# Loads of the first stage asked for in the order of their use, x five tiles ahead, and two row tiles turned ahead of the first projections

### Which function is being tuned?

```python
xn = _layernorm(x, axis=-1)                      # (x - mean) / sqrt(var + 1e-5)
q = (xn @ Wq.T) -> [b, 32 heads, t, 32] * 32**-0.5
k = (xn @ Wk.T) -> [b, 32 heads, t, 32]
v = (xn @ Wv.T) -> [b, 16 heads, t, 64]
aw = softmax(q @ k.T);  aw = aw[:, :, 0] - lam * aw[:, :, 1]
attn = (rms-normed aw @ v) * g * (1 - LAMBDA_INIT) @ Wo.T
h = silu(xn @ w1.T * s1) * (xn @ w2.T * s2)
h = gelu(h @ h1.T * s);  h = gelu(h @ h2.T * s);  ffn = h @ w3.T * s
return x + attn + ffn
```

### What was edited?

The loads of Wv are asked for ahead of the constants that GpSimd makes. x is asked for five tiles ahead of the turned ones in place of three, and the sixth tile (j = 5) also waits for the second half of Wv. Wk waits for x tile 11 in place of tile 3, Wq for tile 15 in place of tile 7, and the w1/w2 tile for tile 19. TensorE turns two tiles ahead of the first projection in place of four, and two more turns follow the projections n = 0 and 1, so that the later turns of phase 0 fall at n = 5, 7, ..., 27 (before: 1, 3, ..., 23). Block 0 makes its v with the first half of Wv for all four tiles and then with the second. ScalarE copies a turned tile before it works on the statistics of the tile two further. Nothing of the arithmetic changes.

```diff
--- before.py
+++ after.py
@@ -620,7 +620,7 @@
     def block_groups(b):
         v = [("v", tt, dh) for tt in range(4) for dh in range(2)]
         if b == 0:
-            v[1], v[2] = v[2], v[1]
+            v = [("v", tt, dh) for dh in range(2) for tt in range(4)]
         k = [("k", g, 0) for g in range(8)]
         q = [("q", g, 0) for g in range(8)] if b < 4 else []
         return [(b, *x) for x in v], [(b, *x) for x in k + q]
@@ -663,7 +663,7 @@
 
     def turn_after(ph, n):
         if ph == 0:
-            return n in (*range(1, 24, 2), 40, 53, 66, 79)
+            return n in (0, 1, *range(5, 28, 2), 40, 53, 66, 79)
         every = len(phases[ph]) // 4
         return n % every == every // 2 - 1
 
@@ -680,6 +680,8 @@
         return out
 
     stat_at = stat_order()
+
+    FIRST, AHEAD = 2, 5
 
     def ring(k, of):
 
@@ -792,14 +794,14 @@
 
 
     def gpsimd_program(pool):
+        for n in range(2):
+            pool.dma_start(wbuf[n], wv_d[n]).then_inc(s_w[n], 16)
         pool.memset(identb, 0.0).then_inc(s_const, 1)
         pool.wait_ge(s_const, 1)
         pool.affine_select(out=identb, in_=identb, compare_op=OP.not_equal, fill=1.0, base=0,
                            pattern=[[-1, 128]], channel_multiplier=1).then_inc(s_const, 1)
         pool.wait_ge(s_const, 2)
         pool.memset(epsb, EPS).then_inc(s_const, 1)
-        for n in range(2):
-            pool.dma_start(wbuf[n], wv_d[n]).then_inc(s_w[n], 16)
         pool.wait_ge(s_const, 3)
         pool.memset(band, 0.0).then_inc(s_const, 1)
         pool.wait_ge(s_const, 4)
@@ -823,15 +825,16 @@
         pool.wait_ge(s_const, 13)
         pool.affine_select(out=ident_f, in_=ident_f, compare_op=OP.not_equal, fill=1.0, base=0,
                            pattern=[[-1, 128]], channel_multiplier=1).then_inc(s_const, 1)
-        pool.wait_ge(s_xt[3], 16)
+        pool.wait_ge(s_xt[3], 48)
         for n in range(2):
             pool.dma_start(wbuf[2 + n], wk_d[n]).then_inc(s_w[2 + n], 16)
-        pool.wait_ge(s_xt[3], 32)
+        pool.wait_ge(s_xt[3], 64)
         for half in range(2):
             pool.dma_start(bufX[:, 4096 * half:4096 * (half + 1)], wq_d[half]).then_inc(s_wq[half], 16)
         pool.dma_start(scl, sc_d).then_inc(s_cdma[0], 16)
         pool.dma_start(g128, g_d).then_inc(s_cdma[1], 16)
         pool.dma_start(lvs, lv_d).then_inc(s_cdma[2], 16)
+        pool.wait_ge(s_xt[3], 80)
         for k in range(16):
             fetch_wait(pool, 4 + k)
             slot, _ = ring(4 + k, 5)
@@ -853,6 +856,8 @@
         slot, _ = ring(j, 4)
         if j >= 4:
             sp.wait_ge(s_norm, j - 3)
+        if j == 5:
+            sp.wait_ge(s_w[1], 16)
         sp.dma_start(xt[slot], x_d[128 * j:128 * (j + 1), :]).then_inc(s_xt[slot], 16)
 
     def wait_scratch(e):
@@ -929,12 +934,9 @@
         return sorted(out, key=lambda x: x[0])
 
     def sync_program(sp):
-        for j in range(3):
+        for j in range(AHEAD + FIRST):
             load_x(sp, j)
-        turned = 0
-        while turned < 4:
-            load_x(sp, turned + 3)
-            turned += 1
+        turned = FIRST
         for ph in range(NPH):
             for n, (b, kind, a, dh) in enumerate(phases[ph]):
                 i = proj_at[ph] + n + 1
@@ -960,7 +962,7 @@
                                     :, :, 512 * b:512 * (b + 1)]
                             sp.dma_start(dst, src).then_inc(s_stg[slot], 16)
                 if turn_after(ph, n) and turned < 32:
-                    load_x(sp, turned + 3)
+                    load_x(sp, turned + AHEAD)
                     turned += 1
         wait_scratch(sp)
         load_q(sp, 0)
@@ -1130,9 +1132,9 @@
         t.then_inc(s_val, 1)
 
     def tensor_program(pe):
-        for j in range(4):
+        for j in range(FIRST):
             turn_pe(pe, j)
-        turned = 4
+        turned = FIRST
         for ph in range(NPH):
             for n, (b, kind, a, dh) in enumerate(phases[ph]):
                 blk = block(b).rearrange("p (c t) -> p c t", c=8)
@@ -1240,10 +1242,10 @@
     def scalar_program(act):
         rstd_act(act, 0)
         rstd_act(act, 1)
-        for j in range(4):
+        for j in range(FIRST):
+            turn_act(act, j)
             rstd_act(act, j + 2)
-            turn_act(act, j)
-        turned = 4
+        turned = FIRST
         for ph in range(NPH):
             for n, (b, kind, a, dh) in enumerate(phases[ph]):
                 i = proj_at[ph] + n
@@ -1256,8 +1258,12 @@
                     act.activation(stg[slot][:, 512 * a:512 * (a + 1)], ppj[i % 4], AF.Copy,
                                    scale=QK_SCALE).then_inc(s_kqcopy, 1)
                 if turn_after(ph, n):
-                    rstd_act(act, turned + 2)
-                    turn_act(act, turned)
+                    if ph == 0:
+                        turn_act(act, turned)
+                        rstd_act(act, turned + 2)
+                    else:
+                        rstd_act(act, turned + 2)
+                        turn_act(act, turned)
                     turned += 1
         act.wait_ge(s_lamd, 2)
         act.activation(lmt[:, 66:68], lmt[:, 64:66], AF.Exp).then_inc(s_lame, 1)
```

### What does the profiler show before the change?

How to read it: one execution, slowest core, us unless ns; L and a number is a source line. 1 busy time by engine, 2 the same in 40 slices (tenths; PEclk the granted TensorE clock), 3 DMA queues, 4 the chain that set the end, 5 groups by cost and what they waited for, 6 DMA issues and landing times.

```text
span 3878.9 us, 62175 instructions; the slowest of 8 cores (3859.0 to 3878.9 us)
## 1 busy us (share of the span) xinstructions
PE 3776.8 (97%) x21634; PEld 1512.0 (39%) x21634; DVE 2797.7 (72%) x1912; ACT 2705.8 (70%) x2687; POOL 176.7 (5%) x347
## 2 busy tenths in 40 slices
PE   5999999999999999999999998999999989999999
PEld 2444444433333333333333333333333333333333
DVE  4443111158888888888888897888888978888882
ACT  1332111158888888788888886888888868888881
POOL 0000000000000000000000000000000000000000
PEclk8999999999999999999999999999999989999999
DMA  8345455366666656886666568776765568666655
GB/s 183 101 107 110 104 103 107 70 124 127 130 129 126 126 132 180 167 163 130 126 128 129 127 182 173 132 130 131 132 127 132 173 146 158 126 129 129 127 124 166
DMA packets 162300, 518.49 MB, mean 134 GB/s; under 512 B 15408, under 2 KB 64560, under 8 KB 121040
## 3 DMA queue, kind: packets, MB, share of 16 engines
q0 software_dynamic: 46272, 341.99, 48.2%
q1 hardware_dynamic: 115728, 172.53, 15.2%
HBM read 772.41 MB, written 58.72 MB: 214 GB/s over the span
## 4 chain that ended last, share of the span: by engine, by line
PE 91%; DMA 4%; DVE 2%; issue 1%; ACT 1%; SPq 0%; DVEq 0%; ACTq 0%; POOLq 0%
PE psF L1042 47%; PE psV L1127 11%; PE pM L1198 11%; PE psM L1110 8%; PE ppj L1162 6%; PE psF L1052 4%; DMA xt<-x 2%; DVE acc L1476 1%; DMA wb<-h1m 1%; PE psF L1069 1%; PE psF L1081 1%; DMA vb<-v_scr 1%; ACT e L1304 1%; DVE accb L1480 0%; DMA wb<-w_b 0%
## 5 line engine op out<-in xcount | busy, mean ns | idle before, releaser
L1476 DVE TENSOR_TENSOR acc<-acc,e 128x2048 f32<-128x2048 f32 x832 | 1904.5, 2289 | 127.3 <-ACT e L1309 72.4
L1304 ACT ACTIVATE e<-psM,biasb 128x1536 bf16<-128x1536 f32 x1024 | 1576.1, 1539 | 428.0 <-PE psL L1110 221.2
L1042 PE MATMUL psF<-xn_own,wb 128*128 128x512 bf16 x4096 | 974.5, 381 | 12.1 <-DMA wb<-h1m 12.1
L1042 PE MATMUL psF<-bufX,wb 128*128 128x512 bf16 x4096 | 969.9, 381 | 8.5 <-DMA wb<-h1m 8.5
L1042 PEld LDWEIGHTS psF<-xn_own,wb 128*128 128x128 bf16 x4096 | 362.4, 98 | 501.8 <-issue 133.6
L1042 PEld LDWEIGHTS psF<-bufX,wb 128*128 128x128 bf16 x4096 | 363.6, 98 | 497.4 <-issue 125.4
L1127 PE MATMUL psV<-e,vb 128*64 128x512 bf16 x4096 | 492.5, 383 | 3.9 <-DMA vb<-v_scr 3.9
L1198 PE MATMUL pM<-xn_own,wb 128*128 128x512 bf16 x2048 | 442.3, 379 | 1.6 <-DVE stg L1393 1.1
L1110 PE MATMUL psM<-qb,kb 32*128 32x512 bf16 x3072 | 401.4, 385 | 11.9 <-ACT e L1304 8.6
L1309 ACT ACTIVATE e<-psR,biasb 128x512 bf16<-128x512 f32 x512 | 347.9, 679 | 0.1
L1309 ACT ACTIVATE e<-psL,biasb 128x512 bf16<-128x512 f32 x512 | 347.7, 679 | 0.1
(11 more groups left out here) (107 smaller groups left out, 2109.1 us busy)
## 6 DMA issues: line engine op xcount, KB each, us to landing
wb<-h1m POOLq DMA_DIRECT2D x128, 1024.0 KB, 9.5
wb<-h2m POOLq DMA_DIRECT2D x128, 1024.0 KB, 8.8
kb<-k_scr SPq DMA_DIRECT2D x128, 256.0 KB, 5.0
vb<-v_scr SPq DMA_DIRECT2D x128, 256.0 KB, 5.5
wb<-w_b POOLq DMA_DIRECT2D x32, 1024.0 KB, 6.5
xt<-x SPq DMA_DIRECT2D x32, 512.0 KB, 8.6
wb<-w12m POOLq DMA_DIRECT2D x16, 1024.0 KB, 11.6
a_scr<-astg SPq DMA_DIRECT2D x32, 384.0 KB, 9.3
```

What stands on the lines that cost most here:

```text
L1042: t = pe.matmul(pf, wbuf[slot][:, 128 * n:128 * (n + 1)], src_of(kind, c)[:, 512 * n:512 * (n + 1)], start=(n == 0), stop=(n == 31))
L1304: act.activation(eb[i % NE][:, 0:1536], psM, AF.Exp, bias=biasb[:, h:h + 1]).then_inc(s_exp, 1)
L1476: dve.tensor_add(acc, acc, ee).then_inc(s_add, 1)
```

### How long did it take before?

| | |
|---|---|
| time, median of 3 runs | 3879.59 us (3878.79 to 3879.87) |
| span of the profiled execution | 3878.9 us |
| spans of the 8 cores | 3859.0 to 3878.9 us |
| cores 1, 3, 4, 6 | 3875.9 to 3878.9 us |
| cores 0, 2, 5, 7 | 3859.0 to 3863.3 us |
| mean granted clock of TensorE | 0.992 to 0.995 |
| PE busy | 3776.8 us (97%) |
| DVE, ACT busy | 2797.7 us (72%), 2705.8 us (70%) |
| chain that ended last | PE 91%, DMA 4%, DVE 2% |

### Did it help?

The edit saved 0.53% of the run time.

| | before | changed |
|---|---|---|
| the runs of the ratio | 3878.79, 3879.59, 3879.87 us | 3861.03, 3862.14, 3864.04 us |
| median of all four runs | 3879.73 us | 3863.09 us |
| ratio, 95% interval | 1 | 0.9947 (0.9931 to 0.9962) |
| profiled execution: span of the slowest core | core 3: 3878.9 us | core 2: 3860.5 us (its time: 3862.14 us) |
| first k projection on that core | 119.1 us | 97.9 us |

The kernel is 0.53% faster, 18.4 us by the two profiled executions.

What follows compares the result with a forecast made beforehand. TensorE waiting for x in the v projections bounds the first stage; start near 20 us plus 62.6 work, 2.5 low clock, 3 wedged turns and 6 waits ends v near 94 us, 25 us earlier: 3855 us, 8 in 10 within 3842 to 3868.

Steps and rivals of the forecast that it cites:

- The strongest rival: V projections: five tiles ahead hide a slow x load, whatever is in flight; alone, k by 104 us, 3865 us or less.
- That TensorE waits in the v projections for x behind weights, and that some 57 us are lost there: First stage, kernel before: v projections end about 119.3 us against 62.6 us of TensorE work, so some 57 us are lost.
- v would end near 94 us, 25 us earlier: End of the 32 v projections on the slowest core: near 94 us after the change, 25 us earlier.
- The 62.6 us of work: TensorE in the v projections: 32 projections at 1.73 us and 16 turned tiles at 0.45 us.
- The start was taken as 20 us: First v projection: hangs on the first half of Wv, 19.5 us to landing from an issue near 1 us.
- The 3 us for the turns wedged between the first projections: Start of the v projections: 3 us added for two tile turns placed between the first projections.
- The 2.5 us of low clock: Start of the v projections: 16 matmuls took 5.79 us against 2 x 1.73, so 2.5 us added.
- 6 us of waits for tiles 12 to 15 beside Wk: Later v projections: 6 us added for waits on x tiles 12 to 15, asked for beside Wk.
- With five tiles ahead they have three turns (about 12 us) of room: X tiles 12 to 15: about 12 us of room, though a load beside weights took up to 25 us.
- Everything behind shifts by the same amount: Rest of the kernel after v: bound by TensorE in a fixed order, so it shifts by the same 25 us.
- Four of the other cores may gain less without setting the time: Other cores: four end some 16 us earlier in the table and may gain less without setting the time.
- The way to the other side: Wk and Wq land late, x tiles stall turns by 25 us each, k waits some 8 us: 3888 us; slower 0.03.

### Why was the prediction right in its sum, and which steps missed?

The main cause of the outcome is the holding back of Wk, Wq and the first w1/w2 tile. Before, 10 MB of f32 weights that nobody needed before 119 us were asked for from 22.5 us on and flew beside the x tiles; an x tile took 25.42 us to land, and TensorE stood for 20.38 us behind it. That tile was also the first behind a 1 MB store of v in the same queue. With only the three waits that hold them back added to the kernel before, the time fell to 0.9953 of it, of the 0.9947 that the whole change gives; with only these waits taken out of the changed kernel it rose to 0.9972. The strongest rival, that asking for x further ahead is what helps, gave 0.9984 on its own. What the store of v adds was not tried by itself: beside Wk the store took 19.1 us and the tile behind it 21.4 us, and with Wk held back further 8.0 and 10.2 us, which TensorE did not feel.

Point by point, for the slowest core:

- That TensorE waits in the v projections for x behind weights, and that some 57 us are lost there: held. The v projections ended at 119.1 us (119.3 by the sum).
- v would end near 94 us, 25 us earlier: it ended at 97.9 us, 21.2 us earlier. The 62.6 us of work held. The start was taken as 20 us and came at 16.2 us, as the first half of Wv lands well ahead of the second. The 3 us for the turns wedged between the first projections were mis-sized: TensorE stood 6.02 us for the turn of tile 3, whose load, asked for at 2.45 us, landed only at 24.8 us beside Wv. The 2.5 us of low clock were mis-sized too: three stretches ran low, 8 matmuls in 3.57 us, 32 in 9.39 us and 16 in 5.00 us, where the same numbers later took 1.89, 7.07 and 3.62 us: 5.4 us in all. The misses have both signs, 3.8 us gained at the start against 3.0, 2.9 and 1.2 us lost by the wedged turns, the clock and the later waits, so that the sum came nearer than its terms.
- 6 us of waits for tiles 12 to 15 beside Wk: right in place and size. TensorE waited 6.82 us behind tile 14 and 0.34 us before that. With Wk held back to tile 15 that wait was gone and k started at 88.6 us.
- "With five tiles ahead they have three turns (about 12 us) of room": the room of tile 14 was 18.4 us, from its request at 59.68 us to 78.08 us, when TensorE was ready to turn it. The load took 21.4 us, and statistics, normalization and turn came 3.8 us later, which gives the 6.82 us. From 12 us of room and a load of up to 25 us some 13 us would have come out, so that the 6 us were near is in part luck. The step also left out the store of v ahead of the tile.
- That five tiles ahead give room is true against the kernel before (18.4 us against 8.9 us for the tile that held up TensorE), but not by moving the request: two tiles fewer are turned first, every turn stands four projections later, and in the order of the programs the request of a tile is as far ahead of its first projection as before, 13 projections. With three ahead in the changed kernel the gain was gone (0.9996, k at 118.9 us), as other tiles then stood first behind the stores of v, and a third such wait fell into the v projections. So five is a condition of the gain, and on its own it gives 0.16% of the 0.53%.
- "Everything behind shifts by the same amount": nearly. The stage ended 22.1 us earlier, but from there to the end the slowest core took 3.7 us longer. The largest new wait of TensorE in that part is 3.7 us for a k tile at 1570 us, where the slowest core before had none; but its waits for loads from 800 us on add up to 26.8 us before and 25.9 us after, and what differs is TensorE's busy time in that part, 3471.5 us against 3468.0 us. Why it is longer stays open.
- "Four of the other cores may gain less without setting the time": right that most of them gain less, wrong that they do not set the time. They reached the w1/w2 stage 17.4 to 21.8 us earlier, the other four 21.0 to 27.1 us (core 0 went from 354.77 to 337.34 us, core 3 from 361.94 to 334.87 us). The slowest core afterwards was one of the four, core 2: it reached that stage 17.6 us earlier (357.45 to 339.84 us), but its time from there to the end went from 3505.9 to 3520.7 us.
- The way to the other side, a stall of 25 us moved to Wk and k left waiting: it did not come. Wk, asked for at 55.3 us, took 15.9 us to land (median of its halves), and k never waited for it. The mechanism is there in small: the changed kernel still loses 6.82 us to it.

The early start, the part that the timeline shows most plainly (16.2 us against 28.6 us with four tiles turned first), was worth 4.9 us at the end of v and 0.09% in the ratios (0.9956 against 0.9947), which is less than their intervals: of the 12.4 us the changed kernel loses 6.02 us behind tile 3.

The parts do not add. Holding back alone gave 0.47%, everything but holding back 0.28%, together 0.53%: both shorten the same waits for x.

### What carries over to other kernels?

When a stage opens with more loads than its work can hide, sort them by the moment of their first use and let none fly beside one that is needed sooner; hold a later one back with a wait on a nearer one. Measure how far ahead a load is asked for in time, from its request in the trace to the moment at which the waiting engine is ready for it: 8.9 us in the kernel before and 18.4 us in the changed one, for the tile that held up TensorE. The number of tiles ahead does not tell enough, as with three ahead one kernel kept most of the gain and another lost it all. Look also at what stands ahead of the load in its own queue: once the first four tiles were turned, each wait of TensorE over 5 us came from the first tile behind a store. After such a change look for the next collision at the places where the held-back loads now fall; here they fell on tiles 12 to 15 and, moved once more, on the stores of v.

### What did the runs show of the hardware?

**A small load beside large ones gets little, and less behind a store of small packets.** In the changed kernel an x tile of 512 KB took 4.0 us at best. In the kernel before tile 7, with no store ahead of it, took 18.98 us beside Wk. Behind a 1 MB store of v on the same queue a tile took 10.2 us with no weights in flight, 21.39 us beside Wk, 25.42 us in the kernel before and 32.85 us with the weights early; in the last three it landed 2.4 to 3.0 us after the store. The DMA view of the kernel before, 0 to 100 us, core 3 (queue: packets, MB, share of 16 engines' time), shows the sizes:

```profile
DMA packets 7763, 18.86 MB, mean 189 GB/s; under 512 B 480, under 2 KB 4576, under 8 KB 6863
...
q0 software_dynamic: 1104, 7.47, 46.8%
q1 hardware_dynamic: 6655, 11.33, 41.1%
```

The weights' queue (q0) moves 6.8 KB a packet, the other (q1), which carries x and the stores, 1.7 KB. That mean hides two sizes: 4096 packets (4576 - 480) are those of the two stores of v, 512 B each, and the others of q1 have 3.6 KB on average. From 59 to 74 us of the changed kernel, where the store and Wk fly together, q0 moved 266 packets with 1.93 MB and q1 683 with 0.80 MB. The Trainium skill, page "DMA: Bandwidth & Descriptors", section "Queues, rings and completion order", says that each DMA engine takes turns between the queues that have work, a whole packet at a time. By that rule a queue with smaller packets gets the smaller share of the bytes, and the shares here agree with it; the counts are not one to one, so a packet of the view need not be one of the rule, and no run changed the packets, so it is not shown to be the cause.

**One core of each two is slower.** In the profiled execution of the changed kernel the spans of cores 0 to 7 are 3839.6, 3860.2, 3860.5, 3833.7, 3857.1, 3841.7, 3857.8 and 3837.0 us: in each of the pairs 0-1, 2-3, 4-5 and 6-7 one core is 15 to 27 us longer. Before the change it was so too (3859.0 and 3876.5, 3863.3 and 3878.9, 3878.3 and 3862.0, 3875.9 and 3862.7 us), and in all the experiments' profiles (by 8 to 23 us), though not always with the same core behind. The first stage explains only part: from the first w1/w2 matmul to the end core 3 of the changed kernel took 3498.8 us and core 2 took 3520.7 us. What TensorE waited for from 800 to 3870 us (total us, times, longest) on core 2:

```profile
PE psF L1044 <- DMA wb<-h1m: 15.4, 4, 7.6
PE psM L1112 <- ACT e L1310: 8.4, 6, 1.9
PE psV L1129 <- DMA vb<-v_scr: 5.3, 1, 5.3
...
PE psM L1112 <- DMA kb<-k_scr: 3.7, 1, 3.7
```

and on core 3, its partner:

```profile
PE psM L1112 <- ACT e L1310: 8.4, 6, 1.9
PE psF L1044 <- DMA wb<-h1m: 7.9, 3, 3.5
...
PE psF L1071 <- DMA wb<-wom: 3.2, 1, 3.2
...
PE psV L1129 <- DMA vb<-v_scr: 0.4, 1, 0.4
```

Of the difference of 21.9 us, 14.4 us are in waits for loads: 25.9 us, with 1.5 us in two groups that are not shown, against 11.5 us. The Trainium skill, page "HBM Reference", section "Specifications (TRN2)", says that the two cores of a pair share the bandwidth of one HBM domain; the pairs agree with it, but no run had one core of a pair idle, so it is not shown to be the cause. The metric counts the slower of each two, so a gain at the head of the kernel need not reach the end whole: here 22.1 us became 18.4.

**The clock after a wait.** From 70 to 80 us, where TensorE did nothing, the granted clock of the kernel before was 0.50, which is 1.2 of 2.4 GHz, and 0.73 over the next 10 us of work. In the profiles of all kernels the waits of 3.6 to 20.4 us between projections so cost 1.1 to 2.8 us more than their length: the changed kernel took 5.00 us for 16 matmuls after the 6.82 us wait, against 3.62 us ahead of it.
